# The forget gate beside the cell, and gate i finished ahead of gate g

**Profiler page.** The page is one execution under the profiler, slowest core; times in us unless marked ns, Lnnn a source line. Parts: engine busy times, 40 slices in busy tenths (PEclk is TensorE's granted clock), DMA queues, the critical chain, the costliest instruction groups (busy, mean ns, idle before and its releaser), DMA issues.

```text
span 244.9 us, 12629 instructions
## 1 busy us (share of the span) xinstructions
PE 227.5 (93%) x4631; PEld 193.3 (79%) x4631; DVE 219.7 (90%) x1557; ACT 117.8 (48%) x906; POOL 4.0 (2%) x12
## 2 busy tenths in 40 slices
PE   6999898999989899998989989898999989899993
PEld 4888787878878787887878778787878878787882
DVE  6669999999988989999997989999999999979884
ACT  3445455554544445454553544545554554545441
POOL 1400000000000000000000000000000000000000
PEclk9999999999989979999997979999999999979655
DMA  6000001000010000100010000100001000000000
GB/s 184 12 4 25 24 23 37 25 25 19 19 43 11 21 21 21 32 21 21 11 43 21 11 21 21 32 21 21 21 22 31 21 21 21 12 15 13 15 13 11
DMA packets 11969, 6.20 MB, mean 25 GB/s; under 512 B 1446, under 2 KB 11692, under 8 KB 11948
## 3 DMA queue, kind: packets, MB, share of 16 engines
q1 hardware_dynamic: 11792, 5.66, 8.1%
q10 hardware_dynamic: 156, 0.27, 0.3%
HBM read 3.82 MB, written 2.10 MB: 24 GB/s over the span
## 4 chain that ended last, share of the span: by engine, by line
DVE 61%; PE 21%; ACT 9%; issue 5%; DMA 1%; SPq 0%; ACTq 0%
DVE cell_bank L539 11%; ACT act_bank L453 8%; DVE hT L546 8%; DVE u_low L577 7%; DVE pair L560 6%; DVE u_rest L572 5%; DVE acts L566 5%; PE gate_f L253 4%; DVE x1T L585 4%; DVE h_high L547 4%; PE gate_f L230 4%; DVE outT L593 4%; DVE h_low L553 4%; PE a L279 3%; DVE scan_add L533 3%
## 5 line engine op out<-in xcount | busy, mean ns | idle before, releaser
L253 PEld LDWEIGHTS gate_f<-hT,wh_raw 128*128 128x128 f32 x254 | 42.1, 207 | 38.4 <-DVE hT L546 34.5
L436 ACT ACTIVATE act_bank<-gate_f 128x32 f32<-128x32 f32 x127 | 23.1, 182 | 79.6 <-PE gate_f L253 79.6
L253 PE MATMUL gate_f<-hT,wh_raw 128*128 128x32 f32 x254 | 51.1, 285 | 10.7 <-DVE hT L546 10.7
L271 PE MATMUL a<-h_high,w1x_part 128*128 128x32 f16 x768 | 42.1, 178 | 0.9 <-DVE h_low L553 0.9
L453 ACT ACTIVATE act_bank<-cell_bank 128x32 f32<-128x32 f32 x128 | 23.3, 182 | 36.7 <-DVE cell_bank L539 36.6
L539 DVE TENSOR_TENSOR_SCAN cell_bank<-scan_mul,scan_add 128x64 f32<-128x64 f32 x128 | 38.6, 301 | 1.1 <-ACT scan_add L436 1.1
L279 PE MATMUL a<-acts,w1h_part 128*128 128x32 bf16 x762 | 38.6, 178 | 0.0
L273 PE MATMUL a<-h_low,w1x_fp 128*128 128x32 f16 x256 | 35.7, 178 | 0.0
L539 DVE TENSOR_TENSOR_SCAN cell_kept<-scan_mul,scan_add 128x64 f32<-128x64 f32 x128 | 34.2, 267 | 0.0
L546 DVE TENSOR_TENSOR hT<-out_gate,act_bank 128x32 f32<-128x32 f32 x128 | 23.8, 186 | 10.5 <-ACT act_bank L453 1.2
L271 PEld LDWEIGHTS a<-h_high,w1x_part 128*128 128x128 bf16 x768 | 31.9, 97 | 1.3 <-ACT acts L459 0.9
(11 more groups left out here) (97 smaller groups left out, 612.8 us busy)
## 6 DMA issues: line engine op xcount, KB each, us to landing
xT<-in_x_dram SPq DMA_DIRECT2D x46, 64.0 KB, 1.8
out_dram<-outT SPq DMA_DIRECT2D x32, 64.0 KB, 1.6
wx_s<-in_L_cond_Wx_dram SPq DMA_DIRECT2D x1, 256.0 KB, 2.7
wh_raw<-in_L_cond_Wh_dram ACTq DMA_DIRECT2D x1, 256.0 KB, 2.9
w_raw<-in_L_cond_weight_dram SPq DMA_DIRECT2D x1, 256.0 KB, 3.5
bias_rows<-in_biases_dram ACTq DMA_DIRECT2D x1, 3.0 KB
condT<-in_cond_dram SPq DMA_DIRECT2D x1, 16.0 KB, 2.5
```

Source lines behind the costliest of these rows:

```text
L253: nc.tensor.matmul(gate_step(GATE_F, j), wh_raw[:, GATE_F * P:(GATE_F + 1) * P], hT[:, (j - 1) % RING, :], start=False, stop=True, skip_gr ...
L271: nc.tensor.matmul(to, w1x_part[:, w, q * P:(q + 1) * P], h_high[:, j % PARTS, :], start=False, stop=False, skip_group_check=True)
L436: return nc.scalar.activation(out, gate_step(q, j), func)
```

**Timings so far.**

| | before |
|---|---|
| time, median of 3 runs (lowest to highest) | 246.23 us (245.77 to 249.11) |
| profiled execution, its own time / span | 246.65 us / 244.9 us |
| PE (TensorE matmul) busy | 227.5 us, 93% |
| DVE (VectorE) busy | 219.7 us, 90% |
| ACT (ScalarE) busy | 117.8 us, 48% |
| granted TensorE clock, mean | 0.931 |
| ScalarE idle before the forget sigmoid | 79.6 us in 127 waits |

**Task.**

```python
xW = einsum('ntd,dg->ntg', x, Wx) + b
def step0(h, c, xw_t):
    a = xw_t + h @ Wh                       # gates i, f, o, g side by side
    c = sigmoid(f) * c + sigmoid(i) * tanh(g)
    h = sigmoid(o) * tanh(c)
x = x + layer0(x)
def step1(h, xt):
    m = concatenate([xt, h]) @ weight + bias
    c = tanh(m[:, units:]); g = sigmoid(m[:, :units] + 1.0)
    h = g * h + (1.0 - g) * c
x = x + layer1(x)
```

**Modification.** The forget gate's result moves from the bank of tanh's result to the bank of the cell. ScalarE's wait for `high_ready` ahead of the forget sigmoid goes. TensorE does gate i's low part before gate g's high part, so its wait for `low_ready` stands three matmuls earlier.

```diff
-        forget, tanh_c = act_bank[:, 0:N], act_bank[:, N:2 * N]
+        forget, tanh_c = cell_bank[:, 2 * N:3 * N], act_bank[:, 0:N]
...
                         high(GATE_I, j)
-                        high(GATE_G, j)
                         if first and j == 1:
                             pe.wait_ge(fp16_ready, 1)
                         pe.wait_ge(low_ready, s)
                         low(GATE_I, j, i_summed)
+                        high(GATE_G, j)
                         low(GATE_G, j, g_summed)
...
                 if not first:
-
-                    act.wait_ge(high_ready, s)
                     act.wait_ge(f_summed, s)
                     gate(forget[:, :], GATE_F, j, ACT.Sigmoid).then_inc(f_ready, 1)
```

**After the run.** The kernel now needs 3.4% less time.

| | before | changed |
|---|---|---|
| time, median (lowest to highest) | 247.3 us (245.77 to 249.11), 4 runs | 238.59 us (237.62 to 240.64), 4 runs |
| ratio, 95% interval | | 0.9656 (0.9549 to 0.9763) |
| profiled execution, its own time / span | 246.65 / 244.9 us | 239.52 / 238.0 us |
| mean granted TensorE clock, profiled execution | 0.931 | 0.960 |
| instructions | 12,629 | 12,502 |

The change made the kernel 3.4% faster. The 127 missing instructions are one in each step after the first.

What follows compares the result with a forecast made beforehand. The prediction took VectorE's queue to set the pace, with 61% of the chain that ended last. Its gain was 127 times 0.02 = 2.5 us, less where layer 1 limits, giving 244.0 us, range 241.0 to 247.0.

Steps and rivals of the forecast that it cites:

- Two waits ahead of one activation cost an instruction, and about 0.05 us come back: At ScalarE's forget sigmoid: it began 0.09 us after its sum; dropping one wait was expected to return some 0.05 us.
- Gate g gains only if gate i does, so the two parts need each other: At ScalarE's gates: the new order brings gate i's last matmul forward by up to 0.05 us, gate g's tanh perhaps 0.02 us.
- The scan gains about 0.02 us a step: At VectorE's scan, which waits for its queue turn and gate g: about 0.02 us earlier in each step.
- A stall for the low part could make TensorE pass 0.03 us a step on: Rival at TensorE: 0.05 us stall a step, 0.03 us of it reaching VectorE, about 250 us; slower by over 2%, chance 0.07.
- 127 times 0.02 = 2.5 us: Whole-kernel sum: the scan's gain of about 0.02 us a step, taken 127 times, less where layer 1 limits.

**Why the prediction was wrong.**

The forecast was 244.0 us, 241.0 to 247.0, with faster by over 2% at 0.16. Measured were 238.59 us, beside 247.3 us for the kernel before.

- *Two waits ahead of one activation cost an instruction, and about 0.05 us come back.* Right. The forget sigmoid began 0.09 to 0.10 us after its sum before and 0.03 to 0.04 us after the change, in all 127 steps, and there are 127 instructions fewer. But the reason was incomplete: with the dropped wait put back behind the one for the sum, the kernel kept all 12,629 instructions and still ran in 238.39 us; with it put back ahead of that one it took 246.98 us. The delay comes from the wait that ends late standing in an instruction of its own ahead of the sigmoid. The Trainium skill, on the page "Perfetto Trace Analysis", section "Identifying Dependency Chains", says that instructions which wait on several engines may have extra semaphore instructions put ahead of them. The traces agree: the one wait fewer in each step is 127 instructions fewer.
- *Gate g gains only if gate i does, so the two parts need each other.* Mostly right. TensorE's new order alone left the step at 1.73 to 1.74 us (246.54 us). The wait removed alone took it to 1.72 to 1.73 us, where by this argument it should have gained nothing. The scan had two limits that were not equal: VectorE's queue, which follows gate f's sigmoid, held it at 1.187 us from the new state, and gate g let it start at 1.175 us once the queue came sooner. Only both parts of the change brought it to 1.166 us, and the step to 1.71 to 1.72 us.
- *The scan gains about 0.02 us a step.* Right in size: the common step lost 0.02 us. Counting the one longer step in sixteen, which fell from 1.88 to 1.80 us, sixteen undisturbed steps took 27.88 us before and 27.49 us after, 0.024 us a step, or 3.1 us in 127 steps.
- *A stall for the low part could make TensorE pass 0.03 us a step on.* This rival did not happen; with the new order alone the time was 246.54 us beside 248.09 us, and the common step stayed at 1.73 to 1.74 us.
- *The step that failed: "127 times 0.02 = 2.5 us", taken as the whole of the gain.* It counted every step at full clock. But in the kernel before, 15 steps held 7.1 us of excess in stretches where the granted clock was at 1.2 GHz, and after the change 6 steps held 3.2 us. The clock row of the profile of the kernel before showed those dips, and the prediction had no term for them. With three extra matmuls in TensorE's idle time in every eight steps the dips all but vanish in both kernels, and then the change is worth 240.44 - 236.11 = 4.33 us and not 8.71 us.

The main cause of the measured outcome is thus one delay with two effects. ScalarE's sigmoid of gate f began 0.09 to 0.10 us after its sum, some 0.06 us late, because the wait for that sum stood in an instruction of its own. Without this delay, and with gate i's sum made early enough to follow, each step is 0.02 us shorter, some 3 to 4 us in all. The kernel with the shorter steps also ran with fewer stretches at half clock, which is worth about 4 us more. With the dropped wait put back ahead of the one for the sum, and nothing else, both gains went: mean granted clock 0.938, 246.98 us. The clocks do not overlap: 0.909 to 0.947 in 26 runs of the kernel before, 0.951 to 0.975 in the eight runs of the changed kernel and of the one with the wait put back behind.

It stays open why a step of 1.71 us meets fewer such stretches than one of 1.73 us. TensorE's longest idle time in eight steps is the same, 0.45 us before and 0.46 us after, and its order is ruled out as the reason, since the new order alone had a mean clock of 0.930 and the kernel with the wait put back ahead, in the same order as the changed one, 0.938. No run changed the step's length by other means.

**What to carry to other kernels.**

Where an instruction must wait for two semaphores and one of them always comes last, look at the gap between its releaser's end and the start of the operation, and try the late wait written first: here the placing alone was worth 8.6 us (246.98 against 238.39 us), as much as removing the other wait from the same kernel (238.59 us). About half of that came through the clock. A wait that is long over is not free if it pushes the late one into an instruction of its own.

When pricing a change by steps, add a term for the stretches in which the page's clock row dips: a kernel whose TensorE is 93% busy can still lose 7 us to them, and a few spare matmuls in its longest idle place in eight steps got it back.

**What the runs showed of the hardware that was not expected.**

- Adding matmuls made the kernel faster: three of 256 columns in each group of eight steps brought the mean granted clock from 0.928 to 0.987 and the time from 248.09 to 240.44 us. The Trainium skill, on the page "TensorE: Matmul & The Clock Gate", section "Part 1: The HAM clock gate", says that activity is what releases the throttle. These runs agree: the clock rose with the added work. In the kernel before, the first fall was at 71.3 us, and the longest idle times of TensorE in the two steps ahead were only 0.45 us and 0.23 us, in steps of 1.73 us. The same two gaps stand in every group of eight steps, and most of them no fall followed.
- A wait of ScalarE in an instruction of its own cost 0.05 to 0.07 us when it was the last to be met: the sigmoid began 0.09 to 0.10 us after the sum, against 0.03 to 0.04 us with the wait on the activation. Of two waits ahead of the activation, the one written second was the one in its own instruction, in the kernel before and in both with the wait put back. The Trainium skill, on the page "Perfetto Trace Analysis", section "Per-engine timelines", draws the sequencer ready for the next instruction only when the wait of an instruction of its own is over, while an activation is decoded and stands in the engine's wait queue until its wait is over. The two lags fit that picture, though no trace shows the decoding.
